# Where the attention weights are prepared: beside the routing, or in the setup and the front loop's first turns

**Profile.** The page is one execution under the profiler, slowest core; times in us unless marked ns, Lnnn a source line. Parts: engine busy times, 40 slices in busy tenths (PEclk is TensorE's granted clock), DMA queues, the critical chain, the costliest instruction groups (busy, mean ns, idle before and its releaser), DMA issues. The chain is left out here.

```text
span 2008.5 us, 37232 instructions
## 1 busy us (share of the span) xinstructions
PE 1806.9 (90%) x12775; PEld 1616.4 (80%) x12776; DVE 1382.0 (69%) x3571; ACT 818.0 (41%) x1945; POOL 968.5 (48%) x1502
## 2 busy tenths in 40 slices
PE   3999996398999999996999999999888899999998
PEld 2676775285998858996999999999875799875998
DVE  3988885754565535653777778877567588795786
ACT  2566663262332652331333333333355333472433
POOL 3666653565555665553556656566332233340431
PEclk7999997699999999997999999999989999999999
DMA  7555522024333233333334343242136021361121
GB/s 207 160 176 177 177 93 71 27 81 129 134 126 120 71 103 112 122 123 106 112 94 127 110 134 121 92 124 71 51 121 181 22 78 58 111 192 48 53 71 59
DMA packets 181942, 218.29 MB, mean 109 GB/s; under 512 B 22874, under 2 KB 165411, under 8 KB 181774
## 3 DMA queue, kind: packets, MB, share of 16 engines
q1 hardware_dynamic: 159006, 166.61, 26.7%
q0 software_dynamic: 18464, 49.49, 7.0%
q10 hardware_dynamic: 4304, 0.02, 0.1%
HBM read 114.94 MB, written 107.22 MB: 111 GB/s over the span
## 5 line engine op out<-in xcount | busy, mean ns | idle before, releaser
L1869 POOL DMA_INDIRECT picked_d<-h,home x160 | 163.6, 1022 | 192.3 <-DVE h L1916 156.7
L1795 ACT ACTIVATE hid<-bank 128x512 f32<-128x512 f32 x160 | 95.6, 597 | 335.6 <-PE bank L130 335.6
L128 PE MATMUL bank<-rows_hi,up_hi 128*128 128x256 f32 x640 | 189.1, 295 | 11.1 <-POOL up_lo L1863 7.1
L130 PE MATMUL bank<-rows_hi,up_lo 128*128 128x256 f32 x640 | 182.5, 285 | 0.0
L129 PE MATMUL bank<-rows_lo,up_hi 128*128 128x256 f32 x640 | 182.4, 285 | 0.0
L128 PE MATMUL bank<-down_hi,hid_hi 128*128 128x256 f32 x640 | 181.2, 283 | 0.0
L130 PE MATMUL bank<-down_hi,hid_lo 128*128 128x256 f32 x640 | 181.2, 283 | 0.0
L129 PE MATMUL bank<-down_lo,hid_hi 128*128 128x256 f32 x640 | 181.1, 283 | 0.0
L1199 POOL DMA_INDIRECT buf_d<-lt,to_row x128 | 134.6, 1052 | 85.3 <-POOL lt L1195 40.7
L1498 PE MATMUL bank<-wconv,knt 128*128 128x128 f32 x1280 | 157.2, 279 | 0.0
L1930 DVE TENSOR_TENSOR hid_lo<-hid,hid_hi 128x512 fp32r<-128x512 f32 x160 | 118.8, 752 | 52.2 <-ACT hid_hi L1795 49.4
(11 more groups left out here) (318 smaller groups left out, 5587.4 us busy)
## 6 DMA issues: line engine op xcount, KB each, us to landing
buf_d<-zeros SPq DMA_DIRECT2D x16, 1360.0 KB, 7.4
rows_in<-buf_d SPq DMA_DIRECT2D x80, 272.0 KB, 2.8
lt<-ln_d SPq DMA_DIRECT2D x128, 128.0 KB, 2.2
picked_d<-nothing SPq DMA_DIRECT2D x32, 512.0 KB, 3.2
job_picked<-picked_d SPq DMA_DIRECT2D x64, 256.0 KB, 2.9
x<-in_x SPq DMA_DIRECT2D x16, 512.0 KB, 4.1
after_d<-after SPq DMA_DIRECT2D x16, 512.0 KB, 2.9
ln_d<-ln SPq DMA_DIRECT2D x16, 512.0 KB, 2.9
```

The source lines that it names most:

```text
L128: pe.matmul(dst, hi, mhi, start=start and i == 0, stop=False)
L130: mm = pe.matmul(dst, lo, mhi, start=False, stop=end)
L1795: act.activation(dst[:, 2 * half:2 * half + 2].rearrange("p f c -> p (f c)"), bank[half][:], ACT.Gelu_apprx_tanh).then_inc(e_hid, 1)
L1869: pool.indirect_dma_start(picked_d, bass.IndirectOffsetOnAxis(home[i % TAG_RING][:, r:r + 1], axis=0), h2[p][:, r], None, bounds_check=PIC ...
```

**Starting point.**

| | before |
|---|---|
| median of 3 runs | 2015.42 us |
| the profiled execution: time, span | 2010.27 us, 2008.5 us |
| TensorE, VectorE, ScalarE, GpSimd busy over the span | 90%, 69%, 41%, 48% |
| setup block | 0 to 32.3 us |
| front loop, 52 to 70 us: TensorE, VectorE, ScalarE, GpSimd busy | 16.05, 17.08, 7.49, 8.55 us of 18 |
| front loop, 106 to 160 us: the same | 52.35, 47.72, 35.99, 34.00 us of 54 |
| front's end, 322 to 343 us: the same | 9.86, 6.67, 7.63, 3.39 us of 21 |
| routing, 343 to 384 us: the same | 10.89, 37.92, 8.69, 25.14 us of 41 |
| granted TensorE clock in those four | 0.82, 1.00, 0.73, 0.50 |
| the 32 matmuls of W1 with `lna_b`, in the routing block | 6.96 us |
| last large load of the setup (`ga_row`) | issued at 16.2 us, 7.3 us to landing |

**Task.**

```python
x = L0_attn_x                                   # (4, 2048, 256)
xn = _layernorm(x, axis=-1)
s = _L0_attn_ref(xn, ...)                       # attention branch
g = _silu(_L0_ffn_ref(xn, ...))                 # expert branch
return x + s * g

def _L0_attn_ref(x, Wq, bq, ...):
    Q, K, V = layer_norm(x @ Wq + bq, ...), layer_norm(x @ Wk + bk, ...), layer_norm(x @ Wv + bv, ...)
    phiQ, phiK = tanh(Q @ Wphi_q + bphi_q) + 1, tanh(K @ Wphi_k + bphi_k) + 1
    ...
    attn = attn + transpose(gamma * (conv + conv_b))
    attn = layer_norm(attn, lna_g, lna_b)
    return attn + (gelu(attn @ W1 + b1) @ W2 + b2) + x

def _L0_ffn_ref(hidden_states, ...):
    ...                                         # norm, qkv, softmax over 4 positions, projection, norm
    probs = softmax(ln2 @ router_weight.T)
    top_p, top_i = jax.lax.top_k(probs, 2)
    pos = (cumsum(onehot, axis=0) * onehot).sum(-1) - 1
    keep = pos < 1280
    ...                                         # rows to 16 experts, and back with their gates
```

**Modification.** The high and low parts of `wa` and `w2`, the scaling of `wphi` and the matmuls behind the bias `b1c` move into the setup block; the low parts of `wa` and `w2` are now made by VectorE instead of GpSimd. The scaling and the split of `w1` and the scaling of `wconv` move into the front loop's turns 1 and 2, with the low part on VectorE too. ScalarE normalizes the front loop's first turn in the setup block. The small vectors are loaded in another order and counted by other semaphores. The load of attention's first x (`open_load`) is issued at SyncE's turn 16, ahead of the stores of turn 12, instead of after all turns.

```diff
-        LOADS, FRONT_LOADS, SMALL_LOADS, MASK_STEPS = 8, 6, 19, 20
+        LOADS, FRONT_LOADS, SMALL_LOADS, WA_LOADS, MASK_STEPS = 8, 6, 16, 3, 20
...
 # setup, gpsimd
+                    pool.wait_ge(sums_made, 2)
+                    for i, g in enumerate((lnq, lnk)):
+                        for j in range(HALVES):
+                            step(pool.tensor_scalar(wphi[:, i, j], wphi[:, i, j], g[:, 0, j:j + 1], None, ALU.mult))
...
 # setup, scalar
+                                            (lna[:, 0], "lna_g", loaded), (lna[:, 1], "lna_b", loaded), (b1c[:], "b1", loaded)):
+                        load(dst, name, done)
                     act.wait_ge(small_in, 16 * SMALL_LOADS)
                     act.activation(phik_zero[:], bphi[:, 1], ACT.Tanh).then_inc(phi_zero, 1)
+                    act.wait_ge(wa_in, 16 * WA_LOADS)
+                    act.activation(wa_s[0][:], wa[:], ACT.Copy).then_inc(wa_high, 1)
+                    act.wait_ge(x_in[0], 16)
+                    act.wait_ge(x_norm, X_NORM)
+                    for k in range(S):
+                        act.activation(xn[0][:, k], x[0][:, k], ACT.Identity,
+                                       bias=norm[0][:, 1, k:k + 1], scale=norm[0][:, 0, k:k + 1]).then_inc(xn_made, 1)
+                    act.wait_ge(xn_made, S)
+                    for k in range(S):
+                        act.activation(xn1[:, k], xn[0][:, k], ACT.Identity, bias=one_col[:, 0:1],
+                                       scale=norm[0][:, 2, k:k + 1]).then_inc(xn1_made, 1)
+                    act.wait_ge(loaded, 16 * LOADS)
+                    act.activation(w2_s[0][:], w2, ACT.Copy).then_inc(act_step, 1)
...
 # setup, tensor
+                    pe.wait_ge(loaded, 16 * LOADS)
+                    for n in range(MLP // P):
+                        for j in range(HALVES):
+                            last = pe.matmul(bank[6][:, n:n + 1], w1[:, j, n * P:(n + 1) * P], lna[:, 1, j:j + 1],
+                                             start=j == 0, stop=j == 1)
                     last.then_inc(sums_made, 1)
...
 # setup, vector
+                    dve.wait_ge(wa_high, 1)
+                    dve.tensor_tensor(wa_s[1][:], wa[:], wa_s[0][:], ALU.subtract).then_inc(wa_high, 1)
                     dve.wait_ge(small_in, 16 * SMALL_LOADS)
...
+                    dve.wait_ge(act_step, 1)
+                    dve.tensor_tensor(w2_s[1][:], w2, w2_s[0][:], ALU.subtract).then_inc(wa_high, 1)
...
 # front loop, sync
+                        if is_turn(t, BT):
+                            for g in range(2):
+                                open_load(sp, 0, g)
                         t = t.back(4)
...
                     turns(sp, BT, 4, turn, 5)
-                    for g in range(2):
-                        open_load(sp, 0, g)
...
 # front loop, gpsimd
+                        if is_turn(t0, 2):
+                            step = Chain(pool, pool_step, MASK_STEPS + 4)
+                            pool.wait_ge(conv_in, 16 * H)
+                            step(pool.tensor_scalar(wconv[:], wconv[:], gamma[:, 0:1], None, ALU.mult))
+                            for j in range(HALVES):
+                                step(pool.tensor_tensor(wconv[:, j, 2], wconv[:, j, 2], ident[:], ALU.add))
...
 # front loop, scalar, end of a turn
+                        if is_turn(t0, 1):
+                            step = Chain(act, act_step, 1)
+                            for j in range(HALVES):
+                                step(act.activation(w1[:, j], w1[:, j], ACT.Copy, scale=lna[:, 0, j:j + 1]))
+                            step(act.activation(w1_s[0][:], w1[:], ACT.Copy))
...
 # front loop, vector, end of a turn
+                        if is_turn(t0, 1):
+                            dve.wait_ge(sums_made, 3)
+                            dve.tensor_tensor(b1c[:], bank[6][:, 0:MLP // P], b1c[:], ALU.add).then_inc(wa_high, 1)
+                        if is_turn(t0, 2):
+                            dve.wait_ge(act_step, 4)
+                            dve.tensor_tensor(w1_s[1][:], w1[:], w1_s[0][:], ALU.subtract).then_inc(wa_high, 1)
...
 # routing: gpsimd's part goes, and of tensor, scalar and vector what prepared weights
-                    pool.wait_ge(loaded, 16 * LOADS)
-                    pool.wait_ge(wa_high, 1)
-                    pool.tensor_tensor(wa_s[1][:], wa[:], wa_s[0][:], ALU.subtract).then_inc(wa_high, 1)
...
-                    pool.wait_ge(act_step, 1)
-                    step(pool.tensor_tensor(w2_s[1][:], w2, w2_s[0][:], ALU.subtract))
-                    pool.wait_ge(act_step, 4)
-                    step(pool.tensor_tensor(w1_s[1][:], w1[:], w1_s[0][:], ALU.subtract))
...
-                    dve.wait_ge(sums_made, 3)
-                    step(dve.tensor_tensor(b1c[:], bank[4][:, 0:MLP // P], b1c[:], ALU.add))
```

More of the change, by code:

```diff
@@ L76, in exists, with is_turn @@
     return not isinstance(step.n, int) or 0 <= step.n < count
+def is_turn(step, k):
+    return isinstance(step.n, int) and step.n == k
 def later(step, k):
@@ L253, in build @@
         act_step, wa_high, sums_made = sem("act_step"), sem("wa_high"), sem("sums_made")
+        xn = [sb(f"xn{p}", [P, S, E], into=front_only) for p in range(2)]
+        xn1 = sb("xn_twice", [P, S, E], into=front_only)
+        xn_made, xn1_made = sem("xn_made"), sem("xn1_made")
         X_NORM = 8
-        LOADS, FRONT_LOADS, SMALL_LOADS, MASK_STEPS = 8, 6, 19, 20
+        LOADS, FRONT_LOADS, SMALL_LOADS, WA_LOADS, MASK_STEPS = 8, 6, 16, 3, 20
         def rows_of(dram, step):
@@ L281, in build @@
             bcast = sb("bcast", [P, 2, HALVES, P], F32, own)
-            front_in, small_in = sem("front_in"), sem("small_in")
+            front_in, small_in, wa_in = sem("front_in"), sem("small_in"), sem("wa_in")
             conv_blank = sem("conv_blank")
@@ L346, in _ @@
                     for i, name in enumerate(("Wq", "Wk", "Wv")):
-                        load(wa[:, :, i * E:(i + 1) * E], a[name].rearrange("(j p) n -> p j n", p=P), loaded)
+                        load(wa[:, :, i * E:(i + 1) * E], a[name].rearrange("(j p) n -> p j n", p=P), wa_in)
                     load(w1[:], a["W1"].rearrange("(j p) n -> p j n", p=P), loaded)
@@ L365, in _, with load @@
                 def _(act):
-                    FRONT_VECTORS = ("ln1_weight", "ln1_bias", "ln2_weight", "ln2_bias")
-                    def load(dst, name):
+                    def load(dst, name, done):
                         with nc.allow_non_contiguous_dma(reason="vectors down the partitions"):
[L370 to L377, removed]
+                            act.dma_start(dst, col(a[name])).then_inc(done, 16)
@@ new lines, in _ @@
+                    for dst, name, done in ((ln1w[:], "ln1_weight", front_in), (ln1b[:], "ln1_bias", front_in),
+                                            (ln2w[:], "ln2_weight", front_in), (ln2b[:], "ln2_bias", front_in),
+                                            (lnk[:, 0], "lnk_g", small_in), (lnk[:, 1], "lnk_b", small_in),
+                                            (bphi[:, 0], "bphi_q", small_in), (bphi[:, 1], "bphi_k", small_in),
+                                            (lnq[:, 0], "lnq_g", small_in), (lnq[:, 1], "lnq_b", small_in),
+                                            (lna[:, 0], "lna_g", loaded), (lna[:, 1], "lna_b", loaded), (b1c[:], "b1", loaded)):
+                        load(dst, name, done)
@@ L390, in _ @@
                     pe.wait_ge(small_in, 16 * SMALL_LOADS)
+                    for j in range(HALVES):
+                        pe.matmul(bank[3][0:1, 0:E], lnk[:, 1, j:j + 1], wphi[:, 1, j], start=j == 0, stop=j == 1)
                     for n in range(HALVES):
                         for j in range(HALVES):
[L393 to L396, removed]
+                            last = pe.matmul(bank[2][:, n:n + 1], wphi[:, 0, j, n * P:(n + 1) * P], lnq[:, 1, j:j + 1],
+                                             start=j == 0, stop=j == 1)
+                    last.then_inc(sums_made, 1)
+                    pe.wait_ge(loaded, 16 * LOADS)
+                    for n in range(MLP // P):
+                        for j in range(HALVES):
+                            last = pe.matmul(bank[6][:, n:n + 1], w1[:, j, n * P:(n + 1) * P], lna[:, 1, j:j + 1],
+                                             start=j == 0, stop=j == 1)
                     last.then_inc(sums_made, 1)
@@ L433, in _ @@
                     step(dve.tensor_scalar(phik_zero[:], phik_zero[:], 1.0, None, ALU.add))
+                    dve.wait_ge(act_step, 1)
+                    dve.tensor_tensor(w2_s[1][:], w2, w2_s[0][:], ALU.subtract).then_inc(wa_high, 1)
         with ExitStack() as own:
-            xn = [sb(f"xn{p}", [P, S, E], F32, own) for p in range(2)]
-            xn1 = sb("xn_twice", [P, S, E], F32, own)
             xnt = sb("xnt", [P, HALVES, S * P], F32, own)
@@ L457, in build @@
```

(26 more changed lines are left out.)

**Outcome.** Change in run time: -0.69%.

| | before | after |
|---|---|---|
| median of 11 runs | 2015.52 us | 2001.89 us |
| lowest, highest | 2008.39, 2023.54 | 1995.44, 2009.41 |
| after / before | | 0.9931 (95% interval 0.9913 to 0.9949) |
| the profiled execution: span | 2008.5 us | 1999.4 us |

The kernel is 0.7% faster, 13.6 us by the medians. The interval goes from 0.5% to 0.9%.

The account below looks back on a forecast made before the run. It took VectorE's chain to bound the routing and TensorE the front loop. Gains of 11.5 + 3.4 + 1.5 = 16.4 us took 2015.4 to 1999.0 us, between 1991.5 and 2007.0.

Parts of the forecast that it names:

- 11.5 us less there: Routing stage: taking GpSimd's weight work from beside VectorE's chain gives about 11.2 us, the moved bias sum 0.3 us.
- The four operations: VectorE's routing chain: operations of 3.61, 2.72, 4.70 and 5.40 us fall to 1.23 to 1.36 each, giving about 11.2 us.
- the price where GpSimd is quiet: Routing: an operation of VectorE's chain on 128x1024 elements takes 1.23 us without GpSimd's work beside it.
- The early request for attention's first x: End of the front loop: x asked for earlier removes ScalarE's wait before the closing rows, 3.4 us.
- the start: Setup and first turns: 5 us ahead, less the cost of work added to the first turns, 1.5 us net gain.
- The lead: Setup: 4.15 us of ScalarE work moves in, and setup ends near 31 instead of 32.3 us; 5 us ahead.
- The W1 work: First turns: ScalarE gets about 4.2 us before turn 1's normalization, on TensorE's path; VectorE gets about 2.7 us.
- GpSimd's scaling of wconv in turn 2: First turns: listed only as GpSimd getting 6.2 us of work, with no separate cost stated.
- The way to end slower: Setup and first turns: all moved work lands in series, 22 us against some 15 gained, about 2022 us; slower: chance 0.03.

**Why the prediction came out as it did.**

The kernel became faster mainly because GpSimd's work on the weights no longer runs beside VectorE's chain in the routing stage. The forecast was 11.5 us less there; it was 12.2 us, from 40.6 to 28.4. With GpSimd's three subtractions alone put back beside the chain, and all else as changed, three of its operations were 4.33, 4.44 and 5.40 us long again instead of 1.22, the stage took 38.9 us, and the kernel 2011.36 us, 0.999 of the kernel before (interval 0.998 to 1.000), where the change has 0.993. With GpSimd's scaling of `wconv` alone put back there, the stage took 30.0 us; these 10.5 and 1.7 us make up the 12.2. This term was sound in its mechanism. The four operations gave back 11.5 us where 11.2 were forecast, and 0.4 us came from three others that had taken 1.36 to 1.38 us. One row was misread without harm: the operation of 1.23 us at 352.09 us, taken as the price where GpSimd is quiet, began while GpSimd scaled `wphi`. The price is right all the same: 1.23 us at 343.26, before GpSimd's first operation there, and 1.22 or 1.23 after the change.

The early request for attention's first x was forecast at 3.4 us from the wait that ScalarE showed. It was worth 3.0: with the request alone put back late, ScalarE waited 2.85 us again, and the stretch from the last logits to the routing grew from 2.49 to 5.46 us.

The step that failed is the start, counted as a net gain of 1.5 us: 5 us of lead, less 3.5 for the work put into the first turns. The first transposes came 6.1 us earlier, but x of turn 5 was asked for 2.4 us later than before in the profiled execution and 0.5 us later in two other traces of the same front loop, not 1.5 earlier. Three things were wrong:

- The lead was counted in full, but VectorE sets the pace of these turns. Its first products came only 3.2 to 4.1 us earlier, as it then waited 2.8 to 3.9 us for turn 2's x, which is asked for behind two fills of 1.36 MB. With the W1 work and wconv both out of the front its first products were 3.5 us ahead and its second 3.3. A spell of the lower clock in that one trace then left 1.8 us at turn 5.
- The W1 work was priced by ScalarE's 4.2 us on TensorE's path. Those do show in x of turn 3, asked for at 42.0 to 42.3 us without that work and at 45.7 to 47.3 with it. What lasts is VectorE's low part, 2.5 to 2.7 us on the engine that sets the pace. With the W1 work in, VectorE's second set of ten products begins at 62.0 to 62.7 us, where it began before (62.65); without it, at 58.6 and 59.3. With the W1 work alone out of the front, x of turn 5 was asked for at 81.36 us against 84.04, in two traces with the same spell of the lower clock.
- GpSimd's scaling of wconv in turn 2 was listed with its 6.2 us and given no price of its own, although the same conflict as in the routing was the largest term of the forecast. VectorE's ten products beside it took 5.73 us instead of 3.46. With this scaling alone back in the routing, they took 3.44 us, and the load of x for turn 5 went out at 79.7 and 80.4 us in two traces, against 82.1 and 82.2 us with it.

So some 3.5 us of lead reached VectorE, and the work in the first turns cost about 4 (an estimate from these traces: 82.1 against 78.2, which is the 79.8 without either part less 1.6 for the spell of the lower clock). In the profiled execution a spell of the lower clock after TensorE's wait for VectorE added 1.7 us, which two other traces with the same code don't show, and the end of the loop drained 1.9 us slower, which stays unexplained. Ahead of the routing the change was thus 1.2 us slower in this pair of traces, and 0.6 us faster with another trace of the same front, instead of 4.9 us faster.

The sum still came near, 2001.9 us where 1999.0 was forecast, and part of that is luck. The part behind the routing, with no change in it, took between 1617.9 and 1634.3 us in eight traces, and the two medians lie 13.6 us apart where the marks of the profiled pair account for 10.9.

The way to end slower, that all that moved lands in series in setup and the first turns, did not come. The setup ended earlier: most of the work added to it ran while loads were still on their way, and the rest ran beside TensorE's matmuls of W1, which began at 23.1 us, when the last load had landed, took 6.99 us and now set the setup's end. In turns 1 and 2, of 11.8 us of work (4.2 on ScalarE, 2.7 on VectorE, 4.9 on GpSimd) about 4 showed at turn 5.

**What to carry to other kernels.**

Work beside a chain that sets the time isn't free merely because it is on another engine: look for one operation that is long beside a neighbour and short without it, and price the move by that, on both sides. The same work moved to a new place meets a new neighbour there; ask of each moved piece what VectorE reads at that moment. Work on the engine that sets the pace is paid in full, as the low part of W1 was here with 2.7 us. And a lead at one engine's start is worth only what the engine that sets the pace, and its next load, can follow. Last, before two traces are compared at a mark, look whether both had TensorE's lower clock on the way: it moved the request for turn 5's x by 1.7 us, and made a cost of 2.7 us look like one of 0.8.

**What the runs showed of the hardware.**

VectorE's operations with two inputs in SBUF (the memory on the chip that the engines share) and GpSimd's operations held each other up, one waiting for most of the other's length. VectorE's operation on two inputs of 128x1024 elements, begun while a GpSimd subtraction ran, ended 1.07 to 1.09 us after that one in six cases of two traces, however long it had been waiting. That is nearly its own 1.22 us: it did not run slower, it stood and then ran. Beside GpSimd's scaling of wconv, which has one large input, it ended 0.61 to 0.63 us after in four cases of four traces, so part of it ran before that one's recorded end, and beside the short scalings of wphi it took 1.23 to 1.38 us. Where VectorE was first, by 0.04 us, it was unharmed, and GpSimd's subtraction took 4.46 us instead of 3.43; first by 0.01 us, the scaling of wconv took 4.63 us instead of 3.54. Reductions of one input kept 1.22 us beside GpSimd's work, and ScalarE's copies of 1.91 and 2.31 us beside the chain left its operations at 1.22 or 1.23.

This is what the Trainium skill says in "SBUF — State Buffer", section "Who interferes with whom": a VectorE instruction with two inputs in SBUF contends with a GpSimd instruction that reads SBUF, the lock is exclusive and the order of issue decides who blocks, and on this chip a `tensor_reduce` never contends. The traces agree on who waits for whom. They differ a little on the length: a lock held for the whole instruction would have VectorE end 1.22 us behind GpSimd, and it ended 1.08 us behind a subtraction and 0.62 behind the scaling.

Unexpected was how much turns on small differences in the order of issue. Beside the same GpSimd work on wconv the same VectorE operation, the first of the chain, took 3.79 us in one kernel, where GpSimd began 0.37 us ahead of it, and 1.23 in another, where it was 0.01 us ahead of GpSimd and the third took 2.74 instead; and the low clock after a wait of 2.43 us came in one of three traces of the same code.
